# ViT block with memory attention and routed experts: the dense part reordered by halves of groups, the memory term accumulated in the attention bank

### What is the reference?

```python
h = einsum('bnd,ed->bne', patches, W_proj) + b_proj + pos_emb     # 16 images, 36 patches of 768, D = 256
h = concatenate([cls_tok, h])                                     # 37 tokens an image, T = 592
# attention: 4 heads of 64, softmax inside a causal window of one image's tokens, and a memory term
q, k, v = split(layernorm(h) @ Wq.T), ..., ...
attn = softmax(where(causal, q @ k.T, min)) @ v
sq = elu(q) + 1
A_mem = (sq @ mem) / (sq @ z + 1e-6)
g = sigmoid(betas)
h = h + (g * A_mem + (1 - g) * attn) @ Wo.T + bo
# feed forward: layer norm, router, top 2 of 8 experts, capacity 185 rows an expert
logits = clip((layernorm(layernorm(h)) * gamma + beta) @ router_w.T)
top_v, top_i = top_k(logits, 2)
slot = position of the token in its expert                        # a running count over all tokens
hid = silu(x_e @ w1.T) * (x_e @ w2.T);  y = hid @ w3.T            # F = 1024
out = h + sum over the token's two experts of weight * y
```

### What does the change do?

The groups are held 112 columns apart, and queries and keys are projected in two halves of three groups (336 and 262 columns; before 296 and 296). The calls of every engine stand in a written-out list in which the first half's scores, softmax and memory denominators lie between value projections and the second half's projections. The memory term: the sums `sq @ z` are inverted, turned (four rows, fp32, instead of eight rows of high and low parts), spread over partitions by a matmul with `head_rows` and multiplied into `sqT` by VectorE straight from the bank; the product with `mem_bd`, which GpSimd multiplies by the gate beforehand, is then accumulated into the attention bank group by group, and ScalarE copies the bank, where VectorE added the memory term. The output bias is added to `h` by GpSimd, not by a matmul. gamma and beta of the router are folded into its weights and a row `router_c`. The count of earlier rows takes two matmuls a past group for one. Exponentials for elu read the bank directly. The row maxima come out negated. Embedding starts behind twelve bf16 matmuls on a constant tile (before: two fp32 ones on loaded weights), the embedding weights come in three parts for two, later loads wait for earlier ones, and the clearing of `rows_in` goes from VectorE to GpSimd. What is cut from the diff is allocation, semaphores, the same order written out for ScalarE, VectorE and GpSimd, and the host's layout.

```diff
 STEPS = EXPERTS * FC
+TC = (GROUPS - 1) * GP + ROWS[-1] + ROWS[-1] % 2
+TP = GROUPS * GP
+HALVES = (slice(0, HALF_GROUPS * GP), slice(HALF_GROUPS * GP, TC))
+SPAN = [min(GP, TC - g * GP) for g in range(GROUPS)]
+WP_PARTS = 3
...
+            def load_x(g):
+                sp.dma_start(x_sb[g], xT[:, KE * G_ROWS * g:KE * (G_ROWS * g + ROWS[g])].rearrange("p (k c) -> p k c", k=KE)).then_inc(in_x[g], 16)
+
+            load_x(0)
+            sp.wait_ge(in_wp[0], 16)
+            load_x(1)
+            sp.dma_start(pos[:, :], pos_cls).then_inc(in_pos, 16)
+            sp.dma_start(bias[:, :], bias_rows).then_inc(in_pos, 16)
+            sp.wait_ge(in_wp[WP_PARTS - 1], 16)
+            load_x(2)
+            sp.dma_start(w_sb[:, 2, :, :], wqkvoT[:, 2, :, :]).then_inc(in_wv, 16)
+            sp.wait_ge(in_x[1], 16)
+            load_x(3)
+            sp.wait_ge(in_x[2], 16)
+            load_x(4)
+            sp.dma_start(w_sb[:, 0:2, :, :], wqkvoT[:, 0:2, :, :]).then_inc(in_wqk, 16)
+            load_x(5)
+            sp.wait_ge(in_wqk, 16)
+            sp.dma_start(bo_rows[:, :], bo.partition_broadcast(G_ROWS)).then_inc(in_bo, 16)
             sp.dma_start(z_sb[:, :, :], z4).then_inc(in_attn, 16)
             sp.dma_start(mem_bd[:, :, :], mem_diag).then_inc(in_attn, 16)
+            sp.dma_start(mask[:, :], c_mask).then_inc(in_attn, 16)
             sp.dma_start(head_rows[:, :, :], c_head).then_inc(in_attn, 16)
             sp.dma_start(gamma_t[:, :], gamma).then_inc(in_ffn, 16)
...
+            def keep_warm(passes):
+
+                pe.wait_ge(warm_set, 1)
+                for n in range(passes):
+                    pe.matmul(bank[MEM_BANK][:, :], warm[:, 0:P], warm[:, :], start=True, stop=True)
...
-            def keep_warm(passes):
-
-                pe.wait_ge(in_wp[0], 16)
-                for n in range(passes):
-                    pe.matmul(bank[7][:, :], wp_sb[:, 0, 0:P], wp_sb[:, 0:2, :].rearrange("p k d -> p (k d)"), start=True, stop=True)
-
...
-            def project_in(which, n):
-
-                m, hf = WIDE[n]
-                o, rows = bank[QK_BANK[n]][:, 0:HALF], slice(m * P, (m + 1) * P)
-                if which == 1:
-                    pe.wait_ge(q_done, n + 1)
+            def project_in(which, hf, m):
+
+                if m == 0 and which == 0:
+                    pe.wait_ge(hnT_lo_done, HALF_GROUPS * (hf + 1))
+                if m == 0 and hf == 0:
+                    pe.wait_ge(w_hi_done, which + 2)
+                    pe.wait_ge(w_lo_done, which + 2)
+                if hf == 1 and which == 0:
+                    pe.wait_ge(k_done, m + 1)
+                    if m == 1:
+                        pe.wait_ge(sqs_done, 2)
+                if hf == 1 and which == 1:
+                    pe.wait_ge(q_done, 2 + m + 1)
+                    pe.wait_ge(qexp_done, 2 + m + 1)
+                o, rows = bank[QK_BANK[hf][2 * which + m]][:, 0:width(hf)], slice(m * P, (m + 1) * P)
                 for k in range(KD):
-                    pe.matmul(o, w_hi[:, which, k, rows], hnT_hi[:, k, half(hf)], start=(k == 0), stop=False)
-                    pe.matmul(o, w_hi[:, which, k, rows], hnT_lo[:, k, half(hf)], start=False, stop=False)
-                    mm = pe.matmul(o, w_lo[:, which, k, rows], hnT_hi[:, k, half(hf)], start=False, stop=(k == KD - 1))
-                mm.then_inc(qk_in_psum, 1)
-
-            keep_warm(2)
-            for t in range(GROUPS + 3):
-                if t < GROUPS:
-                    embed(t)
-                if t == GROUPS + 1:
-
-                    pe.wait_ge(w_hi_done, 2)
-                    pe.wait_ge(w_lo_done, 2)
-                    for n in range(2):
-                        project_in(0, n)
-                if 2 <= t <= GROUPS + 1:
-                    turn_hn(t - 2)
-                if t >= 3:
-                    value(t - 3)
-            pe.wait_ge(h_copied, GROUPS)
-            for n in range(2, len(WIDE)):
-                project_in(0, n)
-            pe.wait_ge(w_hi_done, 3)
-            pe.wait_ge(w_lo_done, 3)
-            for n in range(len(WIDE)):
-                project_in(1, n)
-
-            def memory_den():
-
-                pe.wait_ge(v_done, GROUPS)
-                for g in range(GROUPS):
-                    R = ROWS[g]
+                    pe.matmul(o, w_hi[:, which, k, rows], hnT_hi[:, k, HALVES[hf]], start=(k == 0), stop=False)
+                    pe.matmul(o, w_hi[:, which, k, rows], hnT_lo[:, k, HALVES[hf]], start=False, stop=False)
+                    mm = pe.matmul(o, w_lo[:, which, k, rows], hnT_hi[:, k, HALVES[hf]], start=False, stop=(k == KD - 1))
+                mm.then_inc((q_in_psum, k_in_psum)[which], 1)
+
+            def denominators(hf):
+
+                pe.wait_ge(k_done, 2 * hf + 2)
+                pe.wait_ge(sq_done, 2 * hf + 2)
+                if hf == 0:
+                    pe.wait_ge(in_attn, 64)
+                    pe.wait_ge(in_ffn, 128)
+                    for k in range(KD):
+                        pe.matmul(bank[MEM_BANK][0:1, 4 * P - EXPERTS:4 * P], beta_t[:, k:k + 1], router_sb[:, k, :],
+                                  start=(k == 0), stop=(k == KD - 1))
+                for n in range(HALF_GROUPS):
+                    g = HALF_GROUPS * hf + n
                     for m in range(2):
-                        if g == 0 or cols(g - 1).stop <= HALF < cols(g).stop:
-                            pe.wait_ge(sq_done, (1 if g == 0 else 3) + m)
-                        mm = pe.matmul(bank[4][0:R, g * HEADS:(g + 1) * HEADS], sqT[:, m, cols(g)], z_sb[:, m, :],
+                        mm = pe.matmul(bank[MEM_BANK][0:ROWS[g], n * HEADS:(n + 1) * HEADS], sqT[:, m, cols(g)], z_sb[:, m, :],
                                        start=(m == 0), stop=(m == 1))
                 mm.then_inc(den_in_psum, 1)
 
-            def memory_turn():
-
-                pe.wait_ge(den_done, 1)
-                for g in range(GROUPS):
-                    R = ROWS[g]
-                    b, c = g // (GROUPS // 2), g % (GROUPS // 2) * G_ROWS
-                    tr = pe.transpose(bank[4 + b][0:2 * HEADS, c:c + R],
-                                      den_split[0:R, g, :, :].bitcast(F32).rearrange("p s h -> p (s h)"), ident[0:R, 0:R])
+            def turn_den(hf):
+
+                pe.wait_ge(den_done, hf + 1)
+                for n in range(HALF_GROUPS):
+                    g = HALF_GROUPS * hf + n
+                    tr = pe.transpose(bank[MEM_BANK][0:HEADS, n * GP:n * GP + SPAN[g]], den[0:SPAN[g], g, :], ident[0:SPAN[g], 0:SPAN[g]])
                 tr.then_inc(denT_in_psum, 1)
 
-            def memory():
-
-                pe.wait_ge(denT_done, 2)
-                for n, (m, hf) in enumerate(WIDE):
-                    if n == 0:
-                        pe.wait_ge(k_done, 4)
-                    if n >= 2:
-                        pe.wait_ge(mem_done, n - 1)
-                    pe.matmul(bank[4 + n % 2][:, 0:HALF], head_rows_r[:, m, :], denT[:, half(hf)], start=True, stop=True)
-                    pe.matmul(bank[6 + n % 2][:, 0:HALF], mem_bd[:, m, :], sqT[:, m, half(hf)],
-                              start=True, stop=True).then_inc(mem_in_psum, 1)
+            def spread(hf, m):
+
+                if m == 0:
+                    pe.wait_ge(denT_done, hf + 1)
+                else:
+                    pe.wait_ge(sqs_done, 2 * hf + 1)
+                pe.matmul(bank[MEM_BANK][:, 0:width(hf)], head_rows[:, m, :], denT[:, HALVES[hf]],
+                          start=True, stop=True).then_inc(spread_in_psum, 1)
 
             def score(g):
                 R = ROWS[g]
-                if g >= 2:
-                    pe.wait_ge(exp_done, g - 1)
+                if g == 0:
+                    pe.wait_ge(mask_set, 1)
+                    pe.wait_ge(qexp_done, 2)
+                if g % HALF_GROUPS == 0:
+                    pe.wait_ge(q_done, 2 * (g // HALF_GROUPS) + 2)
+                    pe.wait_ge(k_done, 2 * (g // HALF_GROUPS) + 2)
+                if g >= 1:
+                    pe.wait_ge(exp_done, g)
                 for hh in range(2):
 
-                    pe.matmul(bank[S_BANK[g % 2][hh]][0:R, 0:2 * R].rearrange("p (h c) -> p h c", h=2), ident_bf[:, 0:R],
+                    pe.matmul(bank[S_BANK[hh]][0:R, 0:2 * R].rearrange("p (h c) -> p h c", h=2), ident_bf[:, 0:R],
                               mask_bf[:, 0:R].unsqueeze(1).broadcast_to([G_ROWS, 2, R]), start=True, stop=False, skip_group_check=True)
                 for hd in range(HEADS):
                     rows = slice(HD * (hd % 2), HD * (hd % 2) + HD)
-                    mm = pe.matmul(bank[S_BANK[g % 2][hd % 2]][0:R, (hd // 2) * R:(hd // 2 + 1) * R], qT[rows, hd // 2, cols(g)],
+                    mm = pe.matmul(bank[S_BANK[hd % 2]][0:R, (hd // 2) * R:(hd // 2 + 1) * R], qT[rows, hd // 2, cols(g)],
                                    kT[rows, hd // 2, cols(g)], start=False, stop=True, skip_group_check=True)
```

(369 more changed lines are left out.)

419 lines of the change are left out of this document (193 added, 226 removed).

### Where does the old version spend its time?

One profiled execution on the slowest core, in us unless ns is written; L12 is line 12 of the kernel. 1 busy time (PEld: TensorE's weight loads), 2 busy tenths in 40 slices (PEclk: granted clock), 3 DMA queues, 4 the chain that ended last, 5 costly groups with the idle time before them and its releaser, 6 DMA issues.

```text
span 247.1 us, 3587 instructions
## 1 busy us (share of the span) xinstructions
PE 221.4 (90%) x1323; PEld 191.9 (78%) x1323; DVE 83.4 (34%) x283; ACT 76.2 (31%) x224; POOL 47.3 (19%) x46
## 2 busy tenths in 40 slices
PE   1979999899988985969999999999999999999970
PEld 0678899447655544459999999999999999999970
DVE  7478944435586444202211111111111111111120
ACT  3345235345352104023522232322222323222220
POOL 2103400000024336300004004022040040220404
PEclk9979999655796555699999999999999999999996
DMA  7947995410002112167429057095290680410101
GB/s 236 329 141 188 338 328 215 203 53 0 21 18 63 58 60 69 49 174 249 183 64 446 5 218 305 0 369 174 81 428 12 212 316 0 170 12 0 23 9 17
DMA packets 10331, 36.04 MB, mean 146 GB/s; under 512 B 3342, under 2 KB 6642, under 8 KB 8010
## 3 DMA queue, kind: packets, MB, share of 16 engines
q1 hardware_dynamic: 7546, 32.84, 36.5%
q0 software_dynamic: 2336, 2.13, 4.4%
q10 hardware_dynamic: 432, 0.85, 1.0%
HBM read 31.31 MB, written 5.35 MB: 148 GB/s over the span
## 4 chain that ended last, share of the span: by engine, by line
PE 75%; DMA 7%; DVE 6%; ACT 3%; POOL 3%; issue 3%; SPq 1%; POOLq 1%
PE bank L560 33%; PE bank L572 16%; DMA x_flat<-in 5%; PE bank L491 4%; PE bank L544 3%; PE bank L445 2%; PE bank L489 2%; PE bank L458 1%; PE bank L585 1%; PE bank L470 1%; POOL token_rows L1075 1%; PE bank L508 1%; PE bank L480 1%; PE bank L444 1%; POOL rstd L1067 1%
## 5 line engine op out<-in xcount | busy, mean ns | idle before, releaser
L560 PE MATMUL bank<-xb,w 128*128 128x185 f32 x512 | 91.4, 321 | 1.1 <-ACT xb L756 1.1
L560 PEld LDWEIGHTS bank<-xb,w 128*128 128x128 f32 x512 | 81.9, 190 | 1.6 <-issue 1.2
L1038 DVE TENSOR_TENSOR hid<-bank,sg 128x185 f32<-128x185 f32 x64 | 22.5, 351 | 113.5 <-ACT sg L768 113.5
L572 PE MATMUL bank<-hid,w 128*128 128x185 f32 x256 | 50.2, 319 | 0.0
L768 ACT ACTIVATE sg<-bank 128x185 f32<-128x185 f32 x64 | 20.9, 327 | 89.0 <-PE bank L560 89.0
L1092 POOL DMA_INDIRECT out<-yw,slot_token x16 | 23.8, 1490 | 118.4 <-ACT yw L788 109.1
L572 PEld LDWEIGHTS bank<-hid,w 128*128 128x128 f32 x256 | 42.1, 189 | 0.0
L1075 POOL DMA_INDIRECT token_rows<-rowbuf,dest x12 | 11.6, 969 | 18.6 <-DVE dest L997 16.7
L342 PE MATMUL bank<-wp_hi,x_hi 128*111 128x256 f32 x36 | 12.1, 337 | 1.9 <-DVE x_lo L844 1.8
L343 PE MATMUL bank<-wp_lo,x_hi 128*111 128x256 f32 x36 | 11.2, 311 | 0.0
L344 PE MATMUL bank<-wp_hi,x_lo 128*111 128x256 f32 x36 | 11.0, 307 | 0.0
(11 more groups left out here) (148 smaller groups left out, 263.5 us busy)
## 6 DMA issues: line engine op xcount, KB each, us to landing
w<-in SPq DMA_DIRECT2D x8, 2048.0 KB, 10.6
w<-in SPq DMA_DIRECT2D x8, 1024.0 KB, 4.8
x_flat<-in SPq DMA_DIRECT2D x6, 333.0 KB, 12.7
token_rows<-rows_in SPq DMA_DIRECT2D x1, 1728.0 KB
rows_in<-token_rows SPq DMA_DIRECT2D x8, 144.0 KB
w_sb<-in SPq DMA_DIRECT2D x1, 1024.0 KB, 12.2
wp_sb<-in ACTq DMA_DIRECT2D x2, 384.0 KB, 5.7
out<-h SPq DMA_DIRECT2D x5, 111.0 KB
```

The source lines that it names most:

```text
L560: mm = pe.matmul(o, w[:, part, k, :], xb[b][:, k, :], start=(k == 0), stop=(k == KD - 1))
L572: mm = pe.matmul(bank[YT_BANK[k]][:, 0:NS], w3[e % 2][:, fc, k * P:(k + 1) * P], hid[:, step % 4, :], start=(fc == 0), stop=(fc == FC - 1))
L1038: dve.tensor_tensor(hid[:, step % 4, :], bank[GU_BANK[step % len(GU_BANK)]][:, NS:2 * NS], sg[:, step % 2, :], ALU.mult).then_inc(hid_done, 1)
```

### What were the times without the change?

| | us |
|---|---|
| time, median of 3 (248.28 to 251.29) | 250.86 |
| span of the profiled execution | 247.1 |
| its TensorE matmul busy time | 221.4 (90%) |
| its VectorE busy time | 83.4 (34%) |
| its ScalarE busy time | 76.2 (31%) |
| its GpSimd busy time | 47.3 (19%) |

### What did the forecast say?

TensorE was taken as the limit where the change acts, later at a low clock, with its work net unchanged: 250.9 - 3 (waits) - 2 (start) - 4 (clock) = about 242 us, between 231 and 251.

### Faster or slower?

Run time went down by 6.7%.

The changed kernel takes 233.62 us (median of 4 executions, 232.27 to 235.11) where the kernel before takes 251.07 us (248.28 to 252.51) beside it: a ratio of 0.933, 95% interval 0.923 to 0.943. The profiled executions have spans of 230.5 and 247.1 us. Single executions of the kernel before differ with their clock: of the 20 that ran beside the experiments 18 took 248.3 to 256.6 us at a mean granted clock of 0.86 to 0.90 and two took 242.1 us at 0.92, while all twelve of the changed kernel took 231.7 to 236.0 us.

A forecast was written before the change was run, and what follows sets the result against it.

The forecast's parts named there:

- The order: projections among the attention at full clock, 4 us: Attention matmuls run among the projections at full clock cost half of what they do at 0.50: 8 us become 4.
- 56 us of slices at 5 to 7 tenths: Nine slices of 6.2 us in the profile page's clock row, read as the stretch where TensorE's clock is low.
- Waits saved, 3 us: Between projection and attention, independent projections fill the first groups' waits: 3 us saved.
- the two waits that the prediction named: TensorE's waits of 0.8 us in front of the spreading and 2.3 us in front of the router.
- Bias matmuls gone, 5.5 us; net work about nothing: TensorE loses 5.5 us of bias matmuls; spreading about 5, products about 5, route and count additions about 3: net about nothing.
- The start, 2 us: In the first 8 us VectorE loses the clearing of the rows and first embeddings start closer together: 2 us.
- The way to the slower side: Single banks for scores, transposes, values make TensorE wait; second half's projections at half clock, 5 us more, 256 us; slower 0.09.

### Why was the prediction right?

The prediction was 242 us, between 231 and 251, faster; 234 us lies inside, near its lower end. Its direction came from the right causes, the clock and the waits, and the terms of both were less than half of what they measured.

**The main cause.** The changed kernel keeps TensorE's clock at 2.4 GHz until 66 us (until 62 and 68 us in two further profiles), where it was at 1.2 GHz from about 45 us, and TensorE waits less. From 18 us to the start of the expert part its busy time fell by 9.0 us and its idle time by 7.6 us, which together are the 16.6 us by which the profiled span fell. The busy time fell through the clock: 41.2 us of it lay at half clock before and 20.7 us after, worth about 10 us, and the work did not shrink. That part is shown by runs in which little else changed. With the same instructions, but the second half's projections ahead of the first score, the changed kernel took 253.1 us for 234, and its clock fell at 45 us again. With ten unused matmuls of 512 columns among the small ones, the kernel before ran at full clock to 66 us and took 244.8 us where its median was 252.1 (two of 20 executions without them kept a high clock by themselves and took 242.1).

**"The order: projections among the attention at full clock, 4 us."** Right in kind, mis-sized: it was about 10 us. The prediction lifted 8 us of matmuls out of half clock; it was about 20 us. It had counted 56 us of slices at 5 to 7 tenths and then took a seventh of them without a reason from a row.

**"Waits saved, 3 us."** This was too small as well: TensorE's idle time in the dense part behind 18 us fell from 10.9 to 3.3 us, 7.6 us less. Besides the two waits that the prediction named it lost one of 2.8 us in front of the transposes of the normalised rows. The two terms are not independent: when only the clock was lifted, by fillers in the kernel before, its idle time rose to 12.2 us. The order has a part in keeping TensorE busy, for with the projections first the changed kernel was idle for 7.4 us; how the rest divides among the other changes no run shows.

**"Bias matmuls gone, 5.5 us; net work about nothing."** The net was right, the work at full clock grew by an estimated 1.3 us. Its parts were off both ways: products and spreading took 7.3 us for the 10 that were estimated (7.8 before), and the additions in route and count 4.4 us for 3 (13.4 us for 9.0 before, 2.4 of them the router's shift). But the price of the bias matmuls is not their busy time. By the medians, taken out of the kernel before they gave 8 us (243.7 for 252.1), and put back into the changed kernel they cost 12 to 16 us (246.2 and 248.3 for 234.0 and 232.3); by the fastest executions it is nothing and 9 us. In a profiled execution with them the clock fell at 54 us, right behind one of them, and the time at half clock doubled to 44.3 us. In another it fell at 34.8 us, 18 us before the first of them, for which no cause was found. Bias and order cannot be added up: each taken back alone gives away most of the median gain or all of it, and in the profiles with either the clock fell earlier.

**"The start, 2 us."** The last embedding matmul starts at 27.3 us for 29.3: as forecast. What gave it is not shown, since no run changed VectorE's clearing alone; TensorE still stood idle for 2.8 us until 16 us, behind the position and bias rows. The 2 us lie in part in the idle time above.

**The way to the slower side** (single banks let TensorE wait, the clock falls earlier, 256 us) did not come with this order. The order with the projections first comes near it in time, at 253 us, but by another way: the second half's projections still ran at full clock there, and the small matmuls behind them at half.

### What carries over to other kernels?

Where a stage of small matmuls (few columns, few rows) runs at half clock although TensorE is busy, look for independent large matmuls that can be put between them before cutting work: the same instructions in another order differed by 19 us of 253. Price such a reorder by TensorE's busy time at half clock that it lifts, half a us for each, and check that the other engines can feed a TensorE twice as fast. And a few small matmuls can cost two to three times their busy time: 5.5 us of them cost 12 to 16 us here by the medians, though in one of the two profiles the clock had fallen before the first of them. A single time says little without the clock beside it, as the kernel before took 242 us in one execution and 257 us in another.

### What did the runs show of the hardware?

The clock fell without waits. In the changed kernel with the denominators tripled, 36 instructions of four columns kept TensorE busy for 4.76 us; 2.4 us into them the clock fell, and it was 0.50 to 54 us. The longest wait of TensorE between 18 us and the fall at 66.8 us in the changed kernel was 0.63 us. The Trainium skill, "TensorE: Matmul & The Clock Gate", section "HAM oscillation — how this bites in real kernels", tells of the clock falling in waits for DMA between bursts of matmuls. These traces show another way to the same loss, since the profile shows TensorE busy throughout. Its advice, to restructure the loop so that TensorE stays warm, fits what the order did here (232 to 234 us mixed, 253.1 us with the projections first).

Each us at half clock cost about half a us: 39.7 us more went with 20.0 us (order; 4.1 us of them were idle time), 21.8 us more with 10.7 us, the added denominators' work included. When the clock falls is not fixed by the program: the changed kernel's three profiles show it at 66.8, 61.8 and 67.9 us. Fillers are not free insurance: ten held the clock in the kernel before, 29 did not in the order with the projections first, and in the changed kernel they cost as much as they returned (235.9 for 234.0 us).
